# Moving small operations in a fused attention and mixture-of-experts kernel: VectorE and GpSimd work, late gate exponentials, one expert read per tile

**Trace summary.** One profiled execution on the slowest core, in us unless ns is written; L12 is line 12 of the kernel. 1 busy time (PEld: TensorE's weight loads), 2 busy tenths in 40 slices (PEclk: granted clock), 3 DMA queues, 4 the chain that ended last, 5 costly groups with the idle time before them and its releaser, 6 DMA issues.

```text
span 1097.1 us, 29495 instructions
## 1 busy us (share of the span) xinstructions
PE 907.1 (83%) x9185; PEld 580.0 (53%) x9185; DVE 777.8 (71%) x1970; ACT 684.8 (62%) x1402; POOL 683.7 (62%) x1018
## 2 busy tenths in 40 slices
PE   5789898988889889889889887678878888998760
PEld 2334444444444344344444443477878878997750
DVE  2888888888888878888887889434433553467655
ACT  1477777767767667667667677354645644555653
POOL 6344558668578576686686586365464455467774
PEclk9899999999999889999999999899999999999995
DMA  8543554454453453453442423321222222265515
GB/s 208 176 139 89 148 174 129 134 179 123 128 181 107 142 162 90 137 152 93 149 143 84 128 71 84 102 78 57 64 60 71 64 70 68 68 210 181 171 47 172
DMA packets 169383, 132.54 MB, mean 121 GB/s; under 512 B 52938, under 2 KB 155377, under 8 KB 169104
## 3 DMA queue, kind: packets, MB, share of 16 engines
q1 hardware_dynamic: 156880, 112.48, 34.4%
q0 software_dynamic: 8704, 17.06, 4.6%
q10 hardware_dynamic: 3648, 1.12, 0.5%
HBM read 71.55 MB, written 61.15 MB: 121 GB/s over the span
## 4 chain that ended last, share of the span: by engine, by line
PE 45%; DVE 17%; POOL 15%; issue 13%; ACT 5%; DMA 3%; SPq 1%; another core or an unknown queue 1%; ACTq 0%; DVEq 0%; POOLq 0%
PE ring L1204 10%; PE ring L1188 9%; DVE negmax L1235 8%; PE ps_v L1124 7%; PE ring L1061 4%; PE ring L1092 3%; POOL probs L637 3%; POOL rows_d L651 3%; PE ring L1107 2%; ACT probs L769 2%; PE ps_m L938 2%; POOL y_d L674 1%; PE ps_m L960 1%; DVE mhl L1252 1%; PE ps_m L949 1%
## 5 line engine op out<-in xcount | busy, mean ns | idle before, releaser
L1235 DVE TENSOR_REDUCE negmax<-ring 128x2 f32<-128x1024 f32 (+3 forms) x512 | 406.5, 814 | 61.5 <-PE ring L1107 52.1
L769 ACT ACTIVATE probs<-ring 128x768 f32<-128x768 f32 (+1 forms) x384 | 336.1, 879 | 145.9 <-PE ring L1061 133.4
L637 POOL TENSOR_SCALAR_AFFINE_SELECT probs<-probs 128x512 f32<-128x512 f32 x256 | 163.4, 641 | 187.2 <-ACT probs L769 183.5
L887 ACT ACTIVATE vpad<-ring,b_s 128x128 f32<-128x128 f32 x576 | 163.9, 370 | 163.1 <-PE ring L1188 107.0
L674 POOL DMA_INDIRECT y_d<-vpad,xs x144 | 148.7, 1033 | 146.1 <-DVE vpad L1519 96.0
L1124 PE MATMUL ps_v<-probs,vpad 128*32 128x512 f32 (+3 forms) x2048 | 189.3, 458 | 7.6 <-POOL probs L637 7.6
L1188 PE MATMUL ring<-vpad,w_t 128*128 128x128 f32 x1152 | 158.3, 281 | 32.9 <-issue 32.8
L1204 PE MATMUL ring<-qarea,vpad 128*128 x1152 | 159.8, 282 | 20.8 <-ACT vpad L887 16.3
L1188 PEld LDWEIGHTS ring<-vpad,w_t 128*128 128x128 f32 x1152 | 142.1, 194 | 40.1 <-issue 39.8
L1204 PEld LDWEIGHTS ring<-qarea,vpad 128*128 128x128 f32 x1152 | 141.4, 193 | 29.6 <-issue 26.8
L651 POOL DMA_INDIRECT rows_d<-xn,slot x128 | 129.2, 1010 | 25.8 <-issue 24.7
(11 more groups left out here) (181 smaller groups left out, 1224.6 us busy)
## 6 DMA issues: line engine op xcount, KB each, us to landing
kside<-qk_d SPq DMA_DIRECT2D x32, 512.0 KB, 6.2
qk_d<-qarea SPq DMA_DIRECT2D x32, 384.0 KB, 2.9
xs<-rows_d SPq DMA_DIRECT2D x144, 66.0 KB
qk_d<-qarea SPq DMA_DIRECT2D x32, 256.0 KB, 2.5
qarea<-qk_d SPq DMA_DIRECT2D x16, 512.0 KB, 7.1
qodd<-qk_d SPq DMA_DIRECT2D x16, 512.0 KB, 6.9
probs<-y_d SPq DMA_DIRECT2D x16, 512.0 KB
xin<-L_attn_x SPq DMA_DIRECT2D x16, 256.0 KB, 3.1
```

The source lines that it names most:

```text
L637: pool.affine_select(out=diag, in_=diag, pattern=[[0, 4], [1, P]], compare_op=ALU.is_ge, fill=0.0, base=0, channel_multiplier=-1).then_inc ...
L769: nc.scalar.activation(of_unit(h // 2, part), ring[:, 2 * part % 3, :, (0, P, P)[part]:S], ACT.Exp, scale=SCALE).then_inc(sem("exp_done"), 1)
L887: ins = nc.scalar.activation(ht[:, n % 4, c, :], ps_a[:, n % 4, c * P:(c + 1) * P], ACT.Gelu_apprx_tanh, bias=b1_s[:, bass.ds(e, 1), c:c + ...
L1235: ins = nc.vector.tensor_reduce(negmax[:, n // 6 % 2, qb, s:s + 2], ring[:, (2 * n + 1) % 3, :, c0:c0 + nk], AX.X, ALU.max, negate=True)
```

**Old kernel.**

| | before |
|---|---|
| time, median of 3 | 1106.02 us (1104.17 to 1106.24) |
| profiled execution | 1099.4 us, span 1097.1 us, mean granted PE clock 0.958 |
| busy share of the span | PE 83%, DVE 71%, ACT 62%, POOL 62% |
| DVE busy, 300 to 540 us (attention alone) | 205.0 of 240 us |
| PE busy, 300 to 540 us | 213.7 of 240 us |
| DVE busy, 740 to 860 us (with expert tiles) | 49.0 of 120 us |
| PE busy, 740 to 860 us | 100.2 of 120 us |
| chain of waits, 380 to 470 us | DVE row maxima 24.7%, DVE `mhl` cast 5.0%, DVE `w1c` of the routing 4.0% |

**Reference program.**

```python
def layer(x):                                        # x: (16, 512, 128), float32
    q, k, v = heads(x @ Wq), heads(x @ Wk), heads(x @ Wv)
    w = softmax(where(causal, -1e6, q @ k.T / sqrt(8)))
    x = layernorm(x + (w @ v) @ Wo + bo)
    xn = layernorm(x) * gamma + beta
    p = softmax(xn @ Wg.T)                           # 8 experts
    t1, t2 = two largest of p
    gates = t1 / (t1 + t2 + 1e-9), t2 / (t1 + t2 + 1e-9)
    out = sum over the two experts of gate * (gelu(xn @ W1[e] + b1[e]) @ W2[e] + b2[e])
    return layernorm(x + out)
```

**Change tried.** Three things are altered. The bias addition of the attention output moves from step 13 to step 10 on POOL and is done in place in `xin`, which has four buffers in place of two (`xbo` goes); row making moves to steps 6, 8 and 9, the scatters from steps 6 to 13 to steps 8 to 15, and DVE's routing operations 2 to 5 from half steps 28 to 31 to half steps 0 to 3 of the next iteration, with those behind them four half steps later. For the last two batches the routing keeps the differences of the logits, and their exponentials and gates are computed after the last expert tile. The expert's number, which DVE read twice for a tile, is read once.

```diff
+    LATE = 2
-        xin = sb("xin", [P, 2, QB, D])
-        xbo = sb("xbo", [P, 2, QB, D])
+        xin = sb("xin", [P, 4, QB, D])
...
-        LG_STEP, RK_STEP = 12, 4
+        LG_STEP, RK_STEP = 12, 6
... (load_x)
-            need(sp, sem("xbo_ready"), 1, i, 1, sem("sp_passed"))
-            need(sp, ready("xT"), 1, i, 1, sem("sp_passed"))
-            sp.dma_start(xin[:, b.parity], x_rows[...
+            need(sp, freed("wo"), 1, b, -3, sem("sp_passed"))
+            sp.dma_start(xin[:, b.value % 4], x_rows[...
... (GpSimd)
-                    if rb.exists(NB) and 7 <= h <= 9:
-                        make_rows(pool, rb, h - 7)
-                    if late.exists(NB) and 6 <= h <= 13:
-                        q, k = (h - 6) // 2, (h - 6) % 2
+                    if rb.exists(NB) and h in (6, 8, 9):
+                        make_rows(pool, rb, (6, 8, 9).index(h))
+                    if late.exists(NB) and 8 <= h <= 15:
+                        q, k = (h - 8) // 2, (h - 8) % 2
...
-                    if nxt.exists(NB) and h == 13:
-                        need(pool, freed("wo"), 1, prev, 1, sem("pool_passed"))
-                        need(pool, sem(f"x_in{nxt.parity}"), 8, nxt, 16 - 8 * nxt.parity, sem("pool_passed"))
+                    if nxt.exists(NB) and h == 10:
+                        need(pool, ready("xT"), 1, nxt, 1, sem("pool_passed"))
...
-                        pool.tensor_tensor(xbo[:, nxt.parity], xin[:, nxt.parity], across(bo_b[:], QB),
-                                           ALU.add).then_inc(sem("xbo_ready"), 1)
+                        x_of = xin[:, nxt.value % 4]
+                        pool.tensor_tensor(x_of, x_of, across(bo_b[:], QB), ALU.add).then_inc(sem("xbo_ready"), 1)
... (ScalarE)
-                    if h == 15:
+                    if h == 15 and rb.exists(NB - LATE):
...
-                if h == 1 and i.plus(-3).exists(NB):
+                if h == 3 and i.plus(-3).exists(NB - LATE):
...
             for n in STEPS:
                 hidden(n)
+                if n == NT:
+                    act.wait_ge(sem("route"), ROUTE * NB)
+                    nc.scalar.activation(late_terms[:, :, :, 0:E], late_diff[:], ACT.Exp, bias=tiny[:, :]).then_inc(
+                        sem("late_exp"), 1)
+                    nc.scalar.activation(late_terms[:, :, :, E], late_best[:], ACT.Exp).then_inc(sem("late_exp"), 1)
... (VectorE)
+                if 12 <= n < 15 and not b.exists(NB - LATE):
+                    keep_exponents(b.value - (NB - LATE), n - 12).then_inc(sem("route"), 1)
+                    return
...
-                        if at >= 26:
+                        if at in (26, 27):
                             route(rb, at - 26)
-                        if at < 9:
-                            route(late, 6 + at)
-                        if at == 10:
+                        if at < 13:
+                            route(late, 2 + at)
+                        if at == 14:
                             route(late, 17)
-                        if at == 11:
+                        if at == 15:
                             rows_of(late)
...
+            experts = {}
             def weights(n):
-                e = expert_of(n)
+                e = experts[n] = expert_of(n)
...
             def result(n):
-                e = expert_of(n)
+                e = experts.pop(n)
...
+                if n == NT + 2:
+                    late_gates()
```

More of the change, by code:

```diff
@@ L165, in build_program @@
         rv = sb("rv", [P, 8, QB])
+        late_diff = sb("late_diff", [P, LATE, QB, E])
+        late_best = sb("late_best", [P, LATE, QB])
+        late_terms = sb("late_terms", [P, LATE, QB, E + 2])
+        late_sum = sb("late_sum", [P, LATE, QB])
         onehot = sb("onehot", [P, QB + 1, E], BF16)
@@ L183, in build_program @@
         b1_r = sb("b1_r", [E * FC, P])
-        b2_b = xin[:, :, :, :].rearrange("p a q d -> p (a q) d")
+        b2_b = xin[:, 0:2].rearrange("p a q d -> p (a q) d")
         xs = sb("xs", [P, RING, ROW])
@@ L362, in load_x @@
                 return
-            need(sp, sem("xbo_ready"), 1, i, 1, sem("sp_passed"))
-            need(sp, ready("xT"), 1, i, 1, sem("sp_passed"))
-            sp.dma_start(xin[:, b.parity], x_rows[bass.ds(b.value * S, S), :].rearrange(
+            need(sp, freed("wo"), 1, b, -3, sem("sp_passed"))
+            sp.dma_start(xin[:, b.value % 4], x_rows[bass.ds(b.value * S, S), :].rearrange(
                 "(i p) d -> p i d", p=P)).then_inc(sem(f"x_in{b.parity}"), 16)
@@ L459, in load_experts @@
                 if part == 0:
-                    sp.wait_ge(sem("xbo_ready"), NB)
-                    sp.wait_ge(ready("xT"), NB)
+                    sp.wait_ge(freed("wo"), NB - 2)
                     sp.dma_start(b2_b, b2.unsqueeze(0).broadcast_to([P, E, D])).then_inc(sem("experts_in"), 16)
@@ L513, in body @@
                             load_attention(sp, i.plus(-1))
-                        if h == 9 and i.value == NB + 2:
+                        if h == 10 and i.value == NB + 2:
                             pad_ends(1)
@@ L626, in _ @@
             pool.memset(terms[:], 1.0)
+            pool.memset(late_terms[:], 1.0)
             pool.memset(tiny[:], math.log(1e-9))
@@ L641, in body @@
                         low_parts(i.plus(2), int(h == 4))
-                    if rb.exists(NB) and 7 <= h <= 9:
-                        make_rows(pool, rb, h - 7)
-                    if late.exists(NB) and 6 <= h <= 13:
-                        q, k = (h - 6) // 2, (h - 6) % 2
-                        if h == 6:
+                    if rb.exists(NB) and h in (6, 8, 9):
+                        make_rows(pool, rb, (6, 8, 9).index(h))
+                    if late.exists(NB) and 8 <= h <= 15:
+                        q, k = (h - 8) // 2, (h - 8) % 2
+                        if h == 8:
                             need(pool, sem("rows_sent"), 16 * TOPK * QB, late, 0, sem("pool_passed"))
@@ L653, in body @@
                             xn[:, late.parity, q, k, :], None).then_inc(sem("rows_sent"), 16)
-                    if nxt.exists(NB) and h == 13:
-                        need(pool, freed("wo"), 1, prev, 1, sem("pool_passed"))
-                        need(pool, sem(f"x_in{nxt.parity}"), 8, nxt, 16 - 8 * nxt.parity, sem("pool_passed"))
-                        if not i.loop and i.value < 0:
+                    if nxt.exists(NB) and h == 10:
+                        need(pool, ready("xT"), 1, nxt, 1, sem("pool_passed"))
+                        if i.value < 0:
                             pool.wait_ge(sem("weights_in"), 16 * WEIGHTS)
-                        pool.tensor_tensor(xbo[:, nxt.parity], xin[:, nxt.parity], across(bo_b[:], QB),
-                                           ALU.add).then_inc(sem("xbo_ready"), 1)
+                        x_of = xin[:, nxt.value % 4]
+                        pool.tensor_tensor(x_of, x_of, across(bo_b[:], QB), ALU.add).then_inc(sem("xbo_ready"), 1)
                     if prev.exists(NB) and h == 14:
@@ L709, in make_rows @@
                     need(pool, ready("nT"), 1, b.plus(-1), 0, sem("pool_passed"))
+                    need(pool, sem("rows_sent"), 16 * TOPK * QB, b, -16 * TOPK * QB, sem("pool_passed"))
                     pool.tensor_copy(xn[:, b.parity, :, :, D].bitcast(I32), dest[:]).then_inc(sem("xn_steps"), 1)
@@ L930, in misc @@
                         break
-                if not i.loop and i.value >= NB and (name, i.value) in (("uT", NB), ("nT", NB + 1)):
+                if not i.loop and i.value >= NB and (name, i.value) in (("aT", NB), ("nT", NB + 1)):
                     pe.wait_ge(sem("route"), ROUTE * (i.value - 3) + 17)
@@ L942, in st_xT @@
                 need(pe, sem(f"x_in{b.parity}"), 8, b, 16 - 8 * b.parity)
-                return tr(lambda q: xin[:, b.parity, q, :])
+                return tr(lambda q: xin[:, b.value % 4, q, :])
             def st_kT(b, place):
@@ L1010, in spare @@
                     elif h == RK_STEP and i.value == NB:
-                        pe.wait_ge(freed("uT"), 2 * NB - 1)
+                        pe.wait_ge(freed("uT"), 2 * NB)
                     elif h == RK_STEP:
@@ L1329, in _, with keep_exponents, late_gates @@
             assert len(ROUTING) == ROUTE
+            def keep_exponents(k, part):
+                if part == 2:
+                    return V.tensor_copy(late_best[:, k], d_best)
+                half = slice(2 * part, 2 * part + 2)
+                return V.tensor_copy(late_diff[:, k, half], diff[:, half])
+            def late_gates():
+                dve.wait_ge(sem("late_exp"), 2)
+                V.tensor_reduce(late_sum[:], late_terms[:], AX.X, ALU.add).then_inc(sem("late_gates"), 1)
+                of = slice((NB - LATE) * QB, NB * QB)
+                dve.wait_ge(sem("late_gates"), 1)
+                V.reciprocal(gates[:, of, 0], late_sum[:].rearrange("p k q -> p (k q)")).then_inc(sem("late_gates"), 1)
```

(23 more changed lines are left out.)

**Effect.** The kernel needs nearly the same time, 0.38% more.

The changed kernel took 1109.78 us in the median of 33 runs (1103.53 to 1115.28), the kernel before 1105.21 us in 33 (1101.04 to 1113.05). The ratio is 1.0038, with a 95% interval of 1.0024 to 1.0051: slower by 0.4%. The profiled execution took 1110.4 us, with a span of 1108.5 us and a mean granted clock of 0.946; that of the kernel before, 1099.4 us, lies 6 us under its median. DVE is busy for 752.0 us in place of 777.8, PE for 915.4 in place of 907.1.

What follows compares the result with a forecast made beforehand. The prediction took the chain of waits between PE and VectorE, partly held by GpSimd, to bound the attention iterations. Shorter holds (24 us), table loads (5 us) and the single expert read (nothing) summed to 29 us less: 1077 us, range 1056 to 1097.

Steps and rivals of the forecast that it cites:

- VectorE is held while GpSimd works on SBUF: Attention iterations: routing's `w1c`, the `mhl` cast and the last routing product run long beside GpSimd operations, 49 us excess.
- Half of the 49 us for which VectorE is held: Attention iterations: moving GpSimd's work off three VectorE operations gains 24 us, PE being nearly as full and next limit.
- The scatters at steps 14 and 15: GpSimd, before inverse roots and masks: waits 2 us an iteration above the saving give about 1130 us; slower, chance 0.07.
- The table loads: ACT during expert tiles: four gelu and exponential reload pairs, 10.3 us, gone but one load; half counted, 5 us.

**Why the prediction was wrong.**

The main cause of the measured 0.4% is that the scatters stand two steps later on GpSimd. With the bias addition moved alone the kernel took 1095.3 us; with the scatters also moved from steps 6 to 13 to steps 8 to 15, and the routing left alone, it took 1117.5 us: 22 us for that shift. With the last four of each batch's eight scatters taken out of steps 12 to 15 of the changed kernel, into the first steps of the next iteration, it took 1069.0 us in place of 1109.8.

The changes add up. The bias addition with the later scatters measured 1.0108 of the time before, the late exponentials with the single read 0.9953; the product is 1.0060, and the whole change measured 1.0038. For the moved routing and row making about -0.2% is left, which is within the intervals.

**VectorE is held while GpSimd works on SBUF.** That was right in the main, and the change did remove most of it: the routing's `w1c` went from 1584 to 183 ns and the last routing product from 859 to 210. The `mhl` cast went only from 509 to 470 ns, since the bias addition met another of these casts at its new step. One reading was too short: `w1c` was not held by the bias addition alone. In the row with 1.91 us it began 0.51 us ahead of the addition, beside a scatter that ended as the addition began. The Trainium skill, page "SBUF — State Buffer", section "Who interferes with whom", says that VectorE and GpSimd share a pair of ports, that a VectorE operation with two SBUF inputs contends with a GpSimd operation that reads SBUF, and that the loser waits out the other's whole operation. The traces agree where the held `w1c` ends 0.12 us behind the 1.28 us bias addition; they differ in one place, told below.

**Half of the 49 us for which VectorE is held would be gained, 24 us, because PE becomes the next limit.** This step failed. Of the 34 us between the forecast and the measured time, 13 lie here and about 22 in the next step. The bias addition moved alone gained 11 us, and not by less holding, for the holds stayed much the same in sum. PE was the fuller engine already, 213.7 against 205.0 of 240 us. The next limit was GpSimd's queue of work up to its mask of step 15, and it was level with VectorE already: in the kernel before, that mask ended at about 406.1 us of its trace and PE came for it at 406.4. With four scatters moved away, the kernel before took 1074.5 us with 37 us of holds left in it, and the changed kernel 1069.0 us with fewer; the late exponentials account for 4.7 of these 5.5 us. With GpSimd's queue short, taking the routing's holds away was worth about 1 us. I took the share of VectorE in the chain of waits for a price, and it only names who released whom last.

**The scatters at steps 14 and 15 could cost 2 us an iteration more than is saved, but the bias addition leaves the same place.** This is the second step that failed, and the larger: the mechanism was named, with 0.07 for a slower kernel, and put at nothing in the sum, and it measured 22 us. I priced it away by adding up GpSimd's work ahead of the mask, and left out where GpSimd is idle. In the changed kernel it waits 1.96 us for ACT before the mask of step 8; in the kernel before, the scatters of steps 6 and 7 stood there, and it did not wait: they filled time that was lost anyway. From the mask of step 8 to that of step 15 it hardly pauses: the stretch took 21.9 us in the kernel before, 21.4 with the bias addition moved alone, and 22.7 with the scatters later too. So the scatter of step 14, 1.0 us and the gaps beside it, delays that mask and the inverse roots by its full length. GpSimd's 62% busy share over the span said nothing of this stretch.

**PE's clock was not in the sum.** Behind the wait of 2.79 us for the mask the granted clock fell to half, and the eight products that follow took 1.94 us in place of the 1.06 us that they take where the wait is 0.28 us. In the kernel before it fell behind the waits for VectorE (1.22, 1.12 and 0.72 us, close together) in 8 of 11 iterations, in the changed one in 10 of 11, and with four scatters moved in none of either kernel. From 110 to 570 us the mean granted clock was 0.95 to 0.98 in the kernel before, 0.95 to 0.96 in the changed one, and 1.00 in both with four scatters moved. So part of what a wait costs is paid behind it, in slower matmuls. As an estimate, the kernel before loses 11 to 16 us to the clock there, a third to a half of the 32 us that it gained when its scatters were moved: 16 from these windows (240 x 0.02 + 220 x 0.05), 11 from its eight iterations with a fall (41.8 to 43.4 us each), against 41.1. Of the 22 us for the later scatters the clock is about half, as an estimate too: an iteration grew by 1.6 us on average, and those without a fall by 0.5 to 0.9.

**The table loads: 10.3 us gone, half of it gained, 5 us.** Right in size: with the late exponentials and the single read alone the kernel took 1101.5 us, 4.7 us less than the kernel before beside it. How much of this is the single read was not measured apart.

**What stays open.** The 11 us of the bias addition moved alone are read from iterations and not isolated: GpSimd's stretch is 0.4 us shorter, as the iterations without a fall of the clock are, and the clock falls less often, in 3 of 11 iterations. Whether a hold of VectorE at the iteration's end costs more than one in its middle, by the clock or otherwise, is not shown. No run removed all holds of VectorE at once, and none held the clock.

**What to carry to other kernels.**

Before a wait is taken off one engine, look in the same step for what the waiting engine would meet next; here a second engine ended within half a microsecond of the first. Price a moved operation by the idle time of its engine at both places, not by the sum of work: a microsecond in a stretch where the engine waits anyway is free, and in a stretch without pauses it moves all that is behind it. And where matmuls wait at the same point of every iteration, read the granted clock behind the wait.

**What was not expected of the hardware.**

VectorE is not held by every GpSimd operation. In the changed kernel `w1c`, with two inputs in SBUF, took 0.18 us inside GpSimd's power operation on 8 elements a partition:

```profile
411.27 1.68 POOL L694 TENSOR_TENSOR rs<-rs,halfneg 128x8 f32<-128x8 f32 x1
...
411.43 0.18 DVE L1316 SCALAR_TENSOR_TENSOR rt<-rt,wtab 128x32 f32<-128x32 f32 x1
```

In the kernel before, the same operation took 1.91 us, to the end of the addition on 512 elements (1.28 us), and another of the routing's operations took 0.64 us, to the end of a mask of 0.63 us beside it. So a long GpSimd operation that moves few elements did not hold VectorE here, and two that move many did. A scatter, 0.98 us, held it in some rows, as with the bias addition moved alone, where `w1c` took 0.49 us from 192.09 on, to the end of a scatter of 0.98 us from 191.57 on. In others it did not: in the changed kernel a routing operation took 0.17 us at 405.88, inside a scatter of 1.00 us from 405.69 on. What parts the two is not known.

The second is how short the waits were behind which the clock fell. In the changed kernel the longest in most iterations was 1.8 to 1.9 us, with waits of 0.3 to 0.8 us ahead of it; in the kernel before they were 1.22, 1.12 and 0.72 us, close together. Behind them the granted clock was at the lower of its two levels: 0.50 from 406 to 410 us in the kernel before, 0.50 from 416 to 418 in the changed one. In the kernel before with four scatters moved, the waits at this place were 0.87, 0.68 and 0.71 us in every iteration, and the clock stayed at 1.00 (110 to 570 us).
